# Mixture of experts: second exchange of rows turned from a gather at the end into a scatter after each slot

**Trace summary.** The page is one execution under the profiler, slowest core; times in us unless marked ns, Lnnn a source line. Parts: engine busy times, 40 slices in busy tenths (PEclk is TensorE's granted clock), DMA queues, the critical chain, the costliest instruction groups (busy, mean ns, idle before and its releaser), DMA issues. The chain is left out here.

```text
span 2761.8 us, 41898 instructions
## 1 busy us (share of the span) xinstructions
PE 2188.1 (79%) x15624; PEld 1422.4 (52%) x15694; DVE 1627.2 (59%) x3375; ACT 1182.3 (43%) x2185; POOL 617.8 (22%) x541
## 2 busy tenths in 40 slices
PE   5987589896439997487789999994877786878678
PEld 3554167573427886244345565562555443455534
DVE  5866955467823333566666666625777533777663
ACT  2133845455113332132235555553665433566442
POOL 2110013132153554201110000002221222222152
PEclk9997799897669998688989999996998998899999
DMA  4113124341431111333411101102000001000100
GB/s 136 46 53 92 40 85 143 118 136 47 204 120 40 47 47 51 88 79 79 122 32 33 29 25 37 25 1 91 1 1 1 11 1 61 1 1 1 41 8 24
DMA packets 103780, 151.80 MB, mean 55 GB/s; under 512 B 25188, under 2 KB 84544, under 8 KB 101056
## 3 DMA queue, kind: packets, MB, share of 16 engines
q1 hardware_dynamic: 100512, 140.73, 16.5%
q0 software_dynamic: 3072, 8.39, 0.9%
HBM read 107.07 MB, written 47.98 MB: 56 GB/s over the span
## 5 line engine op out<-in xcount | busy, mean ns | idle before, releaser
L2688 DVE TENSOR_REDUCE xa_max<-psum 128x1 f32<-128x1024 f32 (+1 forms) x256 | 248.4, 988 | 132.5 <-PE psum L2598 131.9
L2769 ACT ACTIVATE xa_work<-psum 128x1024 f32<-128x1024 f32 (+1 forms) x208 | 212.9, 1024 | 188.9 <-PE psum L2621 187.1
L2636 PE MATMUL psum<-xa_work,xa_values 128*33 128x128 f32 (+1 forms) x3328 | 223.9, 277 | 0.0
L2636 PEld LDWEIGHTS psum<-xa_work,xa_values 128*33 128x33 f32 (+1 forms) x3328 | 168.1, 111 | 73.7 <-issue 70.2
L2959 PE MATMUL psum<-wqkv_l,x_hl_l 128*128 128x512 bf16 x538 | 136.9, 400 | 66.2 <-POOL x_hl_l L3219 33.2
L3325 PE MATMUL psum<-h_ch_f,w_f 128*128 128x512 bf16 (+1 forms) x556 | 136.6, 400 | 34.4 <-issue 13.1
L1838 DVE TENSOR_SCALAR moe_raw<-psum,tile_b 128x256 f32<-128x256 f32 x184 | 78.3, 475 | 137.2 <-PE psum L1673 136.1
L994 POOL TENSOR_TENSOR text_q<-text_q 128x512 bf16<-128x512 f32 x64 | 81.8, 1293 | 344.8 <-ACT text_q L1364 344.6
L1919 POOL TENSOR_TENSOR x_ch<-moe_raw,x_ch 128x512 bf16<-128x512 f32 x92 | 105.6, 1158 | 147.1 <-ACT x_ch L1883 145.1
L1673 PE MATMUL psum<-moe_rows,moe_w 128*128 128x256 bf16 x1104 | 131.7, 277 | 3.0 <-POOL moe_rows L1915 3.0
L2621 PE MATMUL psum<-xa_query_rows,xa_key_rows 98*128 98x512 bf16 (+1 forms) x416 | 127.2, 388 | 8.4 <-ACT xa_work L2769 7.7
(11 more groups left out here) (457 smaller groups left out, 4763.5 us busy)
## 6 DMA issues: line engine op xcount, KB each, us to landing
text_q<-in_moe_w SPq DMA_DIRECT2D x64, 256.0 KB, 3.8
experts<-text_q SPq DMA_DIRECT2D x64, 256.0 KB, 3.0
moe_w<-experts SPq DMA_DIRECT2D x16, 1024.0 KB
xa_key_rows<-cross_keys SPq DMA_DIRECT2D x48, 200.1 KB, 3.4
ctx_chunk<-in_ctxT SPq DMA_DIRECT2D x24, 300.0 KB, 3.0
moe_rows<-slots_in SPq DMA_DIRECT2D x23, 256.0 KB, 2.8
slots_out<-moe_rows SPq DMA_DIRECT2D x23, 256.0 KB, 2.2
cross_keys<-xa_k_hl SPq DMA_DIRECT2D x6, 800.5 KB, 3.7
```

The source lines that it names most:

```text
L2636: ins = pe.matmul(total.ap[a * LANE:a * LANE + VC, c:c + PIECE], t["v"][b][0:rows, kt, first + a, :], exps[0:rows, a, c:c + PIECE], start= ...
L2688: v.tensor_reduce(t["maxes"][n % 2][:, qt * HU + a, part:part + 1], u.wide[:, 0:c1 - c0], AX.X, ALU.max).then_inc(*u.free)
L2769: act.activation(t["exps"][k % EXPS][0:rows], u.wide[0:rows].rearrange("p (m q) -> p m q", q=T), ACT.Exp, scale=1.0 / float(np.sqrt(np.flo ...
```

**Timings so far.**

| | us |
|---|---|
| time, median of 3 runs (2755.95 to 2759.61) | 2757.56 |
| profiled execution, its own time | 2763.08 |
| its span | 2761.8 |
| TensorE busy in the span | 2188.1 (79%) |
| VectorE busy | 1627.2 (59%) |
| ScalarE busy | 1182.3 (43%) |
| GpSimd busy | 617.8 (22%) |
| mean granted clock of TensorE | 0.895 of full speed |

**Reference program.**

```python
x = _layernorm(x + _L0_attn_ref(...))
x = _layernorm(x + _L0_xattn_ref(...))
x = _layernorm(x + _L0_ffn_ref(...))     # the experts
x = _layernorm(x + _L1_attn_ref(...))
...
def _L0_ffn_ref(x, Wg, gamma, beta, W1, b1, W2, b2):       # E, K, D, F = 8, 2, 256, 1024
    xf = x.reshape(-1, 256)
    scores = xf @ Wg
    w, idx = jax.lax.top_k(scores, 2)
    w = jax.nn.softmax(w, axis=-1)
    xhat = (xf - mean(xf)) * jax.lax.rsqrt(var(xf) + EPS)
    normed = xhat[None, :, :] * gamma[:, None, :] + beta[:, None, :]
    h = jax.nn.relu(jnp.einsum('end,edf->enf', normed, W1) + b1[:, None, :])
    out = jnp.einsum('enf,efd->end', h, W2) + b2[:, None, :] + xf[None, :, :]
    cw = jnp.sum(w[..., None] * jax.nn.one_hot(idx, E), axis=1)
    y = jnp.einsum('ne,end->nd', cw, out)
```

**Patch.**

`slots_in` gets a 257th column. It holds a row number: that of the pair (token number, plus 2048 for the second choice), or a number beyond 4095 for rows of the filling. The buffer is filled early in the stage before with zeros and such numbers. The scatter of the normalised rows sends 257 columns, all tiles of the first choice and then all of the second; between them VectorE rewrites the number column. In the slot loop VectorE copies the two number columns of each loaded slot to a small ring (`where`), and GpSimd scatters the slot's result rows by them to `pairs_out`, two indirect transfers a slot, in place of SyncE's store. At the end SyncE loads `pairs_out` with eight plain transfers (group by group), and VectorE waits once a group, with one signal for four additions.

```diff
-def fill_slots(m):
+def fill_slots(m, s, blank, number):
 
-    for a in range(0, SLOTS * SLOT, NTOK):
-        n = min(NTOK, SLOTS * SLOT - a)
-        m.nc.sync.dma_start(m.dram["slots_in"][a:a + n, :], m.dram["x"][0:n, :]).then_inc(*m.slots.filled.up(16))
+    g, n = m.nc.gpsimd, SLOTS * SLOT // P
+    g.memset(blank[:], 0.0).then_inc(*s.blank.up())
...
+    slots = m.dram["slots_in"].rearrange("(n p) c -> p n c", p=P)
+    m.nc.sync.wait_ge(*s.blank(4))
+    m.nc.sync.dma_start(slots[:, :, 0:D], blank[:].unsqueeze(1).to_broadcast([P, n, D])).then_inc(*m.slots.filled.up(16))
+    m.nc.sync.dma_start(slots[:, :, D:ROW], number[:, 1, :].unsqueeze(2), allow_slow_non_contiguous=True).then_inc(*m.slots.filled.up(16))
@@ experts_sp
     def load(j):
         if j > 2:
             sp.wait_ge(*use["turn", j - 3].full)
+            sp.wait_ge(*s.noted(j - 2))
         sp.dma_start(t["x_in"][j % 3], slots_in[j]).then_inc(*x_loaded(s, j).up(16))
 
-    sp.wait_ge(*moved.scattered(16 * PAIRS * TILES))
+    for g in range(B):
+        sp.wait_ge(*scattered(moved, g)(16 * PAIRS * TPB))
     load(0)
     load(1)
     for step in plan:
         kind, j = step[:2]
         if kind == "turn" and j + 2 < SLOTS:
             load(j + 2)
-        elif kind == "second":
-            sp.wait_ge(*use[step].done)
-            sp.dma_start(slots_out[j], t["y_out"][j % 2]).then_inc(*stored(s, j).up(16))
+    for j in range(SLOTS - 2, SLOTS):
+        sp.wait_ge(*sent(moved, j)(16 * 2 * (j // 2 + 1)))
+    sp.wait_ge(*use["second", SLOTS - 1].full)
+    pairs = dram["pairs_out"][0:PAIRS * NTOK, :].rearrange("(k t p) d -> p k t d", k=PAIRS, p=P)
+    for g in range(B):
+        for k in range(PAIRS):
+            sp.dma_start(t["back"][:, k, TPB * g:TPB * (g + 1), :], pairs[:, k, TPB * g:TPB * (g + 1), :]).then_inc(*came_back(moved, g).up(16))
@@ experts_dve
+    for g in range(B):
+        v.wait_ge(*scattered(moved, g)(16 * TPB))
+        v.tensor_copy(t["number"][:, TPB * g:TPB * (g + 1)], t["nth"][:, TPB * g:TPB * (g + 1)]).then_inc(*moved.numbered.up())
...
         if kind == "turn":
+            v.wait_ge(*x_loaded(s, j)(16 * (j // 3 + 1)))
+            if j > 3:
+                v.wait_ge(*sent(moved, j - 4)(16 * 2 * ((j - 4) // 2 + 1)))
+            v.tensor_copy(t["where"][:, j % 4, :], t["x_in"][j % 3][:, :, D:ROW].bitcast(INT).rearrange("p a c -> p (a c)")).then_inc(*s.noted.up())
             v.wait_ge(*u.done)
...
     for g in range(B):
+        v.wait_ge(*came_back(moved, g)(16 * PAIRS))
         for tile in group(g):
-            x = m.x_tok[:, tile, :]
             v.wait_ge(*use["residual", tile].done)
-            v.wait_ge(*came_back(moved, tile)(16 * 2 * PAIRS))
-            for k in range(PAIRS):
-                v.scalar_tensor_tensor(x, t["back"][:, k, tile, :], t["weight"][:, k, tile:tile + 1], x, ALU.mult, ALU.add).then_inc(*s.combined.up())
-                v.wait_ge(*s.combined.now())
+        for k in range(PAIRS):
+            for tile in group(g):
+                x = m.x_tok[:, tile, :]
+                ins = v.scalar_tensor_tensor(x, t["back"][:, k, tile, :], t["weight"][:, k, tile:tile + 1], x, ALU.mult, ALU.add)
+            ins.then_inc(*s.combined.up())
+            v.wait_ge(*s.combined.now())
         norm_dve(m, s, g + 2, m.x_tok, m.x_tok, group(g))
@@ experts_pool
-    for tile in range(TILES):
-        g.wait_ge(*s.normed(tile + 1))
-        for k in range(PAIRS):
+    for k in range(PAIRS):
+        for tile in range(TILES):
+            if k == 0:
+                g.wait_ge(*s.normed(tile + 1))
+            g.wait_ge(*moved.numbered(1 + k * (1 + tile // TPB)))
             to = bass.IndirectOffsetOnAxis(ap=t["slot_i"][:, k, tile:tile + 1], axis=0)
-            g.indirect_dma_start(m.dram["slots_in"], to, t["hat"][:, tile, :], None).then_inc(*moved.scattered.up(16))
-    for j in range(SLOTS):
+            g.indirect_dma_start(m.dram["slots_in"], to, t["sent"][:, tile, :], None).then_inc(*scattered(moved, tile // TPB).up(16))
+
+    def inputs(j):
         x = t["x"][j % 2]
         g.wait_ge(*s.in_high(j + 1))
         g.tensor_tensor(x[:, 1], t["value"][j % 2], x[:, 0], ALU.subtract).then_inc(*s.in_low.up())
+
+    def send(j):
+
+        g.wait_ge(*use["second", j].done)
+        g.wait_ge(*s.noted(j + 1))
+        for a in range(2):
+            where = bass.IndirectOffsetOnAxis(ap=t["where"][:, j % 4, a:a + 1], axis=0)
+            g.indirect_dma_start(m.dram["pairs_out"], where, t["y_out"][j % 2][:, a, :], None).then_inc(*sent(moved, j).up(16))
+
+    inputs(0)
+    for j in range(SLOTS):
         for q in range(4):
             n, hidden, f = 4 * j + q, t["hidden"][j % 2], slice(2 * q, 2 * q + 2)
             g.wait_ge(*s.h_high(n + 1))
             g.tensor_tensor(hidden[:, 1, f, :], t["act"][n % 2], hidden[:, 0, f, :], ALU.subtract).then_inc(*s.h_low.up())
-    for j in range(SLOTS - 2, SLOTS):
-        g.wait_ge(*stored(s, j)(16 * (j // 2 + 1)))
-    for tile in range(TILES):
-        for k in range(PAIRS):
-            where = bass.IndirectOffsetOnAxis(ap=t["slot_i"][:, k, tile:tile + 1], axis=0)
-            g.indirect_dma_start(t["back"][:, k, tile, :], None, m.dram["slots_out"], where).then_inc(*came_back(moved, tile).up(16))
+        if j + 1 < SLOTS:
+            inputs(j + 1)
+        if j:
+            send(j - 1)
+    send(SLOTS - 1)
```

More of the change, by code:

```diff
@@ L865, in bitnet @@
         s = m.signals("f_loaded v_step peak summed scaled ternary scaled_in quantized text_in text_rounded "
-                      "averaged q_summed shifted biased variance deviation normed g_loaded e0_loaded e1_loaded e_high e_low e0_stored e1_stored")
+                      "averaged q_summed shifted biased variance deviation normed g_loaded e0_loaded e1_loaded e_high e_low e0_stored e1_stored blank")
         plans = [attention_plan(layer) for layer in range(2)]
@@ L905, in bitnet @@
             t["o_tok"] = [in_ctx("o_tok%d" % n, [P, P]) for n in range(2)]
-            fill_slots(m)
+            fill_slots(m, s, in_ctx("blank_slot", [P, D]), in_ctx("blank_number", [P, 2, SLOTS * SLOT // P]))
             bitnet_inputs_pe(m, s, t, use)
@@ L1526 @@
 EARLY = 8
+ROW = D + 1
+INT = mybir.dt.int32
 def slots_plan():
@@ L1541, in slots_plan @@
     return plan + [("second", SLOTS - 1)]
-def fill_slots(m):
-    for a in range(0, SLOTS * SLOT, NTOK):
-        n = min(NTOK, SLOTS * SLOT - a)
-        m.nc.sync.dma_start(m.dram["slots_in"][a:a + n, :], m.dram["x"][0:n, :]).then_inc(*m.slots.filled.up(16))
+def fill_slots(m, s, blank, number):
+    g, n = m.nc.gpsimd, SLOTS * SLOT // P
+    g.memset(blank[:], 0.0).then_inc(*s.blank.up())
+    g.tensor_scalar(number[:, 0, :], m.const("ramp")[:, 0:n], float(P), float(PAIRS * NTOK + P - 1), ALU.mult, ALU.add).then_inc(*s.blank.up())
+    g.wait_ge(*s.blank(2))
+    g.tensor_tensor(number[:, 0, :], number[:, 0, :], m.const("left").to_broadcast([P, n]), ALU.subtract).then_inc(*s.blank.up())
+    g.wait_ge(*s.blank(3))
+    g.tensor_copy(number[:, 1, :].bitcast(INT), number[:, 0, :]).then_inc(*s.blank.up())
+    slots = m.dram["slots_in"].rearrange("(n p) c -> p n c", p=P)
+    m.nc.sync.wait_ge(*s.blank(4))
+    m.nc.sync.dma_start(slots[:, :, 0:D], blank[:].unsqueeze(1).to_broadcast([P, n, D])).then_inc(*m.slots.filled.up(16))
+    m.nc.sync.dma_start(slots[:, :, D:ROW], number[:, 1, :].unsqueeze(2), allow_slow_non_contiguous=True).then_inc(*m.slots.filled.up(16))
 def experts(m, gate, split):
@@ L1559, in experts @@
                  seen=[sb("seen%d" % n, [P, EARLY + TILES, NE]) for n in range(2)], place=sb("place", [P, TILES, NE]),
-                 slot=sb("pair_slot", [P, PAIRS, TILES]), slot_i=sb("pair_slot_i", [P, PAIRS, TILES], mybir.dt.int32),
+                 slot=sb("pair_slot", [P, PAIRS, TILES]), nth=m.rows[:, 0:TILES], where=sb("result_row", [P, 4, 2], INT), slot_i=sb("pair_slot_i", [P, PAIRS, TILES], mybir.dt.int32),
                  count=sb("tile_count", [P, NE]), base=sb("tile_base", [P, NE]), owner=sb("tile_owner", [P, SLOTS]),
@@ L1563, in experts @@
                  beta=sb("tile_beta", [P, SLOTS, HALVES]), b1=sb("tile_b1", [P, SLOTS, 8]))
-        raw, rows = sb("moe_raw", [P, 2 * 1024]), sb("moe_rows", [P, TILES, D])
+        raw, rows = sb("moe_raw", [P, 2 * 1024]), sb("moe_rows", [P, TILES, ROW])
         quarter = lambda a, n, dt=F32: a.rearrange("p (n c) -> p n c", c=BANK)[:, n, :].rearrange("p (a c) -> p a c", c=SLOT)
         flat_rows = rows[:].rearrange("p t d -> p (t d)")
[L1567 to L1570, removed]
+        t.update(hat=rows[:, :, 0:D], number=rows[:, :, D:ROW].rearrange("p t c -> p (t c)").bitcast(INT), sent=rows, value=[quarter(raw[:], n) for n in range(2)], act=[quarter(raw[:], 2 + n) for n in range(2)],
+                 y_out=[quarter(flat_rows[:, 0:8 * BANK], n) for n in range(2)],
+                 x_in=[flat_rows[:, 5 * BANK + 2 * ROW * n:5 * BANK + 2 * ROW * (n + 1)].rearrange("p (a c) -> p a c", c=ROW) for n in range(3)],
```

(46 more changed lines are left out.)

**Predicted.** The prediction took the loop as bound by TensorE and the end by no arithmetic, with GpSimd issuing 32 gathers. Saving 14 us at the end, less 0 to 2 us added, gave 2744 us, range 2738 to 2755.

**After the run.** Change in run time: -0.46%.

| | before | after |
|---|---|---|
| time, median of 5 runs, us | 2757.56 (2754.33 to 2762.75) | 2744.89 (2744.36 to 2746.46) |
| span of the profiled execution, us | 2761.8 | 2743.6 |
| from the start of the last result copy to the start of the last copy into `x_ch`, us | 61.2 | 42.0 |
| the last 19 of the 23 result copies, us | 206.1 | 204.0 |

The kernel is 12.7 us faster; the ratio is 0.9954, with a 95% interval from 0.9939 to 0.9968 (8.8 to 16.8 us). The two profiles lie 18.2 us apart, more than the medians do. The first experiment tells why.

The account below looks back on a forecast made before the run.

Parts of the forecast that it names:

- the end before: After the last result copy at 1085.1: store, 32 gathers, additions and normalising, taken to last until 1144.2.
- the end after: After the last result copy: first group loaded at about 1096, four groups of VectorE work, done at 1130.
- The end was bound by GpSimd's issuing of gathers: After the last result copy: 32 gathers, 0.96 us each to issue, about 1.25 us apiece with idle time.
- VectorE adds and normalises until 1144.2, 59 us after the last result copy: End of the kernel before: VectorE works behind the gathers, issued from 1088.0 on, until 1144.2.
- the 14 of the sum: At the end: four groups done at 1130 against 1144.2, so 14 us saved.
- Four MB of plain loads take 27 us, and the first group is there 11 us after the last copy: Loads at the end: some 27 us in all, under 7 us a group, first group there at about 1096.
- Then VectorE takes 8.5 us a group: At the end, from about 1096: VectorE sets the pace, 8.5 us for each of four groups, 34 us.
- The 46 scatters cost TensorE nothing, 0 to 2 us in all: Slot loop: about 58 us more of GpSimd, TensorE hardly affected; all additions together put at 0 to 2 us.
- some 190 of 288 us: Slot loop: GpSimd's busy time with the 46 scatters added, raised from 131.2 us.
- The scatters might take 2 us each because VectorE holds up GpSimd's issues: Rival, slot loop: each slot waits 1 us for low halves, 23 us lost, 2767 us; chance of slower 0.08.
- Nothing in the loop gets faster: Slot loop, 797 to 1085 us: taken as bound by TensorE, busy 273.8 of 288 us, with no gain counted.

Follow-up runs that it names:

- The first experiment: Kernel before, no edit, run once more for a second profile: 2756.12 us in its one run.

**Why the prediction came out.**

The time, 2744.9 us, was forecast as 2744, and the main cause is the forecast one: GpSimd's 32 gathers no longer stand between the last expert's result and the next stage. With the gathers alone replaced by plain loads (a kernel that leaves out the return of the rows to their tokens), the end went from 53.6 to 43.3 us and the kernel from 2754.4 to 2746.1 us. "The end" is the time from the start of the last result copy to the start of the last copy into `x_ch`. Some terms of the sum were off and cancelled, so that a miss of 1 us is in part luck: the end before was taken 7.7 us too long, the end after 5 us too long, and the loop, priced at 0 to 2 us of loss, gained 2.1.

- *The end was bound by GpSimd's issuing of gathers.* Right. In the kernel before, the 32 issues fill 1088.0 to 1128 us, 0.95 us each with 0.30 us between them; the changed kernel has 2.6 us of GpSimd there in place of 30.7. In a second profile of the kernel before VectorE still waited 1.7 us for a gather in the last group. With only the additions grouped and the gathers kept, the kernel became 4.5 us slower (interval 1.7 to 13.2).
- *VectorE adds and normalises until 1144.2, 59 us after the last result copy.* This step read a pause as a property of the kernel. In that profile VectorE stands idle for 4.14 us in the third group and seven additions follow 1.40 us apart in place of 0.51; in a second profile of the same kernel none of this is there, and the end is 7.7 us shorter (53.6 us in place of 61.2). This is the main reason why the two profiles differ by 18.2 us and the medians by 12.7. The end had only 11.5 us to give, not the 14 of the sum.
- *Four MB of plain loads take 27 us, and the first group is there 11 us after the last copy.* Both too long. The loads were issued from 1091.6 to 1097.3 and all had landed by 1105.3, 13.8 us in all, with 385 GB/s from 1097 to 1103 us. The first addition came 9.7 us after the copy's end (1087.56 to 1097.24). No later group waited for its rows, so the error in the total cost nothing.
- *Then VectorE takes 8.5 us a group.* It took 7.1 to 7.7 us. The 8.5 us were those of additions that wait for one another; the change groups them, and with the old form put back eight additions took 4.13 us in place of 3.38 and the end 2.8 us more. That part of the diff was left out of the sum.
- *The 46 scatters cost TensorE nothing, 0 to 2 us in all.* Right in that the loop lost nothing, and wrong in what it rested on. The sum of busy times, some 190 of 288 us, is no measure of the room. With every scatter issued twice the loop lost 36.5 us from TensorE's first matmul in it to the last result copy (7.9 of them before the fourth result copy), although GpSimd was busy for only 76% of the 235 us from 885 to 1120. What counts is when GpSimd's next work is due. The operands are split into a high and a low half, and GpSimd makes each low half once the high one is there. In one slot of the changed kernel the two issues run from 983.4 to 985.7 us, and the next high half of the hidden rows is there at 985.5. With four issues they run from 985.4 to 990.2 and the high half is there at 988.5, so that every later low half of the slot moves back.
- *The scatters might take 2 us each because VectorE holds up GpSimd's issues.* They did not: 0.970 to 0.992 us, all 46.
- *Nothing in the loop gets faster.* This was taken for granted, and missed. The last 19 steps take 204.0 us in place of 206.1. With a plain store put in place of the scatters they took 206.0 again, and TensorE's register load of the expert's number 576 ns in place of 301.

The parts add up by the profiles: plain loads -10.3, scatter in place of the store ahead of them +1.6 (44.8 against 43.3, both with single additions), grouped additions -2.8, which makes -11.5 at the end; the loop -2.1; in all -13.6, where the medians say -12.7 (interval -8.8 to -16.8). Two stretches are left out of this sum. What follows the stage took 1611 to 1616.5 us in the eight profiles, whatever the kernel, and this scatter is not explained. From TensorE's first matmul of the slot loop to the fourth result copy, the four profiles with the old loop took 82.6 to 87.2 us, and the changed kernel, the one with single additions and the one with the plain store 87.1 each. The sum compares 87.2 with 87.1; whether the change costs a us or two there on average is not shown.

The Trainium skill ("SBUF — State Buffer", section "SBUF: two separate sides") calls the port pair that VectorE and GpSimd share an exclusive lock: of a GpSimd operation and a VectorE operation in a two-port mode, or one with two inputs in SBUF against a GpSimd operation that reads SBUF, the one that starts first holds the pair for its whole instruction and the other blocks. Two places in the traces agree with blocking. VectorE's cast of an input tile takes 0.56 us in the kernel before; with the doubled scatters it takes 2.05 us when it starts 0.5 us into the first of two GpSimd subtractions of together 2.27 us, and ends 0.3 us after the second, so it was not let in between the two. It has one input, and its mode is not seen in the trace. And in the first exchange of the kernel before an issue of a scatter, 0.96 us otherwise, took 3.15 beside a VectorE multiplication of 2.80 with two inputs, and ended 0.8 us after it.

**What to carry to other kernels.**

An exchange that has to wait for a loop's end, and whose cost is issuing, is worth doing piece by piece inside the loop, so that only plain loads stay at the end; here, with the additions grouped, 11.5 us of 53.6. Whether an engine has room for it is read from when its next piece of work is due and not from its busy share. Before a long stretch at the end is priced from one profile, look whether like instructions follow at like distances; if not, take a second profile.

**What the runs showed of the hardware.**

- TensorE's load of one number from SBUF into a register took 573 to 582 ns (medians) in kernels whose SyncE had issued a plain store of 256 KB about 0.9 us before, and 300 or 301 ns where GpSimd's scatters carried the same rows. The difference may be the DMA traffic of the moment and not the kind of transfer. At three of the long loads (in the kernel before, at 1003.0, 1047.9 and 1059.2 us) the DMA engines were busy for 0.92 of the time or more, at 320 GB/s and over; at three of the short ones in the changed kernel (995.3, 1006.4 and 1039.7 us) they were idle, as the scatter issued 0.8 to 0.9 us before had not begun to move data. And in the first exchange, with GpSimd's scatters alone under way, such a load took 494 ns in the kernel before and 493 in the changed one. No run separates the two. The loop lost 0.11 us a slot with the loads 0.27 us longer.
- A plain transfer of the 5888 single numbers (4 bytes each) into the 257th column occupied SyncE's queue for 15.5 us and landed after 32.6 us. Nothing waited behind it in the queue, as SyncE issued its next transfer 69 us after this one (265.3 and 334.2 us).
- In the first four slots TensorE stops for 2.0 to 2.4 us a slot, for the copy of the gates, and its granted clock falls to 0.5 (1.2 GHz) afterwards for a few us. How long it stayed there differed between executions of one kernel: the time from TensorE's first matmul of the slot loop to the fourth result copy was 82.6 us in one profile of the kernel before and 87.2 in the other.
